# The causal triangle of the wide self-attention maxima: added by VectorE in PSUM instead of by a mask matmul

## The diff under test

For a unit that fills a bank alone (one tile of 384 or 512 keys, on the diagonal), the mask matmul is left out and VectorE adds the same 128 x 128 triangle to the last 128 columns of the bank, in place, before it reduces the bank. `link` counts the add on a semaphore and makes VectorE wait for it. There are 8 such tiles in each of 4 head groups of 4 chunks, 128 in all. Units of several tiles and the masks of the second layer's cross-attention (also line 836) stay as they were.

```diff
-  causal = [(n - P, P, maskw[:, 0:P])] if pt == 0 else []
+  causal = [(n - P, P, maskw[:, 0:P])] if pt == 0 and len(unit) > 1 else []
...
+  if att == "sa" and pt == 0 and len(unit) == 1:
+      diag = bank[:, w - P:w]
+      link(dve.tensor_tensor(diag, diag, maskw[:, 0:P], ALU.add))
   dve.tensor_reduce(dst, src, AX.X, ALU.max).then_inc(s_max_done, 1)
```

## What the kernel has to compute

```python
def _attn(q, k, v, causal):
    s = jnp.einsum('blhd,bmhd->bhlm', q, k)
    if causal:
        mask = jnp.tril(jnp.ones((Lq, Lk), dtype=bool))
        s = jnp.where(mask, s, -jnp.inf)
    p = jax.nn.softmax(s, axis=-1)
    return jnp.einsum('bhlm,bmhd->blhd', p, v)
...
h = _ln(x, ln1_g, ln1_b)
q, k, v = ...                      # projections, rotary position on q and k
a = _attn(q, k, v, causal=True).reshape(Bx, Lx, E)
x = x + (a @ sa_wo + sa_bo)        # then cross-attention, MLP, second layer
```

## Baseline

| what | value |
|---|---|
| time, median of 3 (lowest to highest) | 981.61 us (980.24 to 981.66) |
| the profiled execution's own time, and its span | 980.38 us, 978.6 us |
| TensorE busy, matmuls | 863.2 us (88%), 5140 of them |
| VectorE busy | 588.7 us (60%), 1347 instructions |
| ScalarE busy | 421.0 us (43%) |
| VectorE maxima (line 1059), 496 reduces | 292.4 us, mean 626 ns |
| idle time of VectorE just before a maximum | 167.4 us |
| TensorE's waits for a maximum, line 834 | 14.3 us in 36 waits |

### Its profile

One profiled execution on the slowest core, in us unless ns is written; L12 is line 12 of the kernel. 1 busy time (PEld: TensorE's weight loads), 2 busy tenths in 40 slices (PEclk: granted clock), 3 DMA queues, 4 the chain that ended last, 5 costly groups with the idle time before them and its releaser, 6 DMA issues.

```text
span 978.6 us, 13706 instructions
## 1 busy us (share of the span) xinstructions
PE 863.2 (88%) x5140; PEld 448.2 (46%) x5140; DVE 588.7 (60%) x1347; ACT 421.0 (43%) x822; POOL 75.4 (8%) x84
## 2 busy tenths in 40 slices
PE   3788876999999999879999859999897999999998
PEld 1534442446443553534465325633333564554465
DVE  4868868864678454896657784676227525338500
ACT  1252521552756255534514431367764324435421
POOL 3111100000001100020000011000000000000210
PEclk9988995999999999998999878999998999999999
DMA  8402622001210010340002010102002002001000
GB/s 304 127 23 64 146 107 66 2 1 33 65 35 1 1 55 12 98 130 2 25 10 65 2 34 1 44 1 66 2 23 65 2 1 66 1 23 45 1 22 22
DMA packets 47013, 43.85 MB, mean 45 GB/s; under 512 B 13510, under 2 KB 44386, under 8 KB 46434
## 3 DMA queue, kind: packets, MB, share of 16 engines
q1 hardware_dynamic: 46948, 42.98, 15.3%
HBM read 13.32 MB, written 2.10 MB: 16 GB/s over the span
## 4 chain that ended last, share of the span: by engine, by line
PE 66%; DVE 20%; ACT 7%; issue 3%; DMA 2%; SPq 2%; ACTq 0%; DVEq 0%
PE ps_misc L780 12%; PE ps_exp L797 11%; PE ps_o L909 11%; PE ps_max L834 8%; PE ps_exp L867 6%; DVE mcol L1059 5%; PE ps_chain L759 4%; ACT probs L1145 4%; DVE swap L973 3%; PE ps_chain L767 3%; PE ps_chain L732 2%; PE ps_exp L872 2%; PE ps_misc L917 2%; DVE rot L982 1%; DVE rot L979 1%
## 5 line engine op out<-in xcount | busy, mean ns | idle before, releaser
L1059 DVE TENSOR_REDUCE mcol<-ps_max 128x1 f32<-128x512 f32 (+5 forms) x496 | 292.4, 626 | 167.4 <-PE ps_max L834 94.7
L1145 ACT ACTIVATE probs<-ps_exp 128x512 f32<-128x512 f32 (+3 forms) x544 | 262.3, 521 | 179.3 <-PE ps_exp L872 65.1
L867 PE MATMUL ps_exp<-QA,KA 98*128 98x512 bf16 (+3 forms) x384 | 118.6, 336 | 16.8 <-ACT probs L1145 13.0
L834 PE MATMUL ps_max<-KA,QA 96*128 96x512 bf16 (+3 forms) x384 | 114.5, 347 | 16.5 <-DMA QA<-part 10.1
L780 PE MATMUL ps_misc<-hT,w_up 128*128 128x512 f32 x256 | 123.8, 606 | 5.3 <-ACT hid L1136 2.0
L797 PE MATMUL ps_exp<-w_down,hid 128*128 128x256 f32 x512 | 122.0, 380 | 0.0
L1136 ACT ACTIVATE hid<-ps_misc,col 128x512 f32<-128x512 f32 x64 | 44.0, 687 | 175.5 <-PE ps_misc L780 175.5
L797 PEld LDWEIGHTS ps_exp<-w_down,hid 128*128 128x128 f32 x512 | 96.4, 190 | 30.0 <-issue 16.9
L1194 POOL TENSOR_TENSOR part<-rot,part 128x512 bf16<-128x512 f32 (+1 forms) x36 | 41.5, 1152 | 780.5 <-DVE part L983 780.5
L867 PEld LDWEIGHTS ps_exp<-QA,KA 98*128 98x128 bf16 x384 | 36.3, 98 | 106.3 <-ACT probs L1145 87.7
L909 PE MATMUL ps_o<-probs,V 128*17 128x512 f32 (+3 forms) x768 | 80.8, 496 | 0.9 <-ACT probs L1145 0.6
(11 more groups left out here) (112 smaller groups left out, 971.9 us busy)
## 6 DMA issues: line engine op xcount, KB each, us to landing
QA<-part SPq DMA_DIRECT2D x72, 128.0 KB, 2.4
QC<-part SPq DMA_DIRECT2D x72, 128.0 KB, 2.4
KA<-part SPq DMA_DIRECT2D x48, 128.0 KB, 2.4
xb<-in_x SPq DMA_DIRECT2D x8, 512.0 KB, 4.3
out<-xb SPq DMA_DIRECT2D x4, 512.0 KB, 3.0
KC<-part SPq DMA_DIRECT2D x24, 77.0 KB, 2.2
w_up<-in_fc SPq DMA_DIRECT2D x1, 1024.0 KB, 7.3
w_down<-in_fc SPq DMA_DIRECT2D x1, 1024.0 KB, 8.5
```

Source lines behind the costliest of these rows:

```text
L834: mm = pe.matmul(dst, q, kk, start=True, stop=not causal)
L867: mm = pe.matmul(bank[:, q0:CH], KA[:, g // NT, hh, (g % NT) * P:(g % NT + 1) * P], QA[:, hh, q0:CH], start=True, stop=(r < 0))
L1059: dve.tensor_reduce(dst, src, AX.X, ALU.max).then_inc(s_max_done, 1)
L1145: act.activation(probs[:, n % 2, h, q0:CH], ps_exp[exp_nth[s] % 2][:, q0:CH], ACT.Exp).then_inc(s_exp_done, 1)
```

## Forecast, written ahead of the run

The prediction took TensorE to bound most of the kernel, with 66% of the chain. Adds costing 7 to 13 us and some more, less 5 us for the matmuls, gave 2 to 8 us, likeliest 6: 987.5 us, between 977 and 998.

## Timing with the edit

Run time went up by 0.8%.

The changed kernel takes 988.87 us (median of 4, from 985.78 to 991.13) against 980.92 us before: a ratio of 1.008 with a 95% interval from 1.0047 to 1.0113, so it is slower by about 8 us. The profiled execution took 985.78 us with a span of 984.0 us, 5.4 us more than the span before; its mean granted TensorE clock was 0.957, against 0.953 before.

What follows compares the result with a forecast made beforehand.

Steps and rivals of the forecast that it cites:

- TensorE and VectorE alternate around the maxima: Around the changed maxima the chain passes between the engines; TensorE holds 66% of the whole chain, VectorE 20%, the maxima 5%.
- a mask matmul is worth at most 0.06 us: On the chain a mask matmul holds 0.06 us beyond the scores' matmul; 128 of them give at most 7.7 us.
- 5 us of 7.7: Of at most 7.7 us of TensorE mask matmuls removed, about 5 us gained, with TensorE on 66% of the chain.
- an add takes 0.31 us: Each VectorE add over 128 PSUM columns was priced like linked operations on 16 partitions; 128 adds make 40 us more.
- the share of the adds that reaches the end: Part of the 40 us of VectorE adds that lengthens the kernel: a sixth to a third, 7 to 13 us.
- The third: VectorE's share of the chain, 196 us, against its 588.7 us busy; upper gauge for how much of the adds counts.
- the sixth: The maxima's share of the chain, 49 us, against their 292.4 us; lower gauge for how much of the adds counts.
- The two terms: About 5 us gained from mask matmuls leaving TensorE, and 7 to 13 us lost to the adds on VectorE.
- the net of 6 us: Likeliest slowdown of the whole kernel, in the upper part of 2 to 8 us net, giving 987.5 us.
- The prediction's way to the other side: VectorE's 167.4 us idle before the reduces swallows the adds: 976 us; chance of faster by over 0.2% was 0.24.
- the longer turn of the bank: Where TensorE and VectorE are balanced, it pulls the chain to VectorE, adding "some more" to the 7 to 13 us.

## Looking back

### Why the prediction was right in direction and near in size, and where its terms missed

The main cause: 128 adds on VectorE, about a third of whose time reached the end. With the adds alone, the mask matmuls kept, the kernel took 995.82 us, 14.6 us more than before; with the mask matmuls left out and no add it took 975.36 us, 5.8 us less. The change does both, and took 988.87 us, 7.95 us more.

- That TensorE and VectorE alternate around the maxima, with TensorE ahead on most of the chain, held: TensorE went from 66% to 61% of the chain, VectorE from 20% to 25%, and TensorE's wait for a free bank from 14.3 to 25.9 us.
- That a mask matmul is worth at most 0.06 us, not its busy mean of 226 ns, held: leaving all 128 out gave 5.8 us, 0.046 us each, and between the kernel with both masks and the changed kernel, each against its own runs of before, lie 6.7 us, 0.052 us each. The Trainium skill, "VectorE: DVE Perf Modes", section "The TRN2 errata", puts a matmul of N columns at the larger of 60 and 6 + N cycles of 2.4 GHz, an estimate of 56 ns for 128 columns; the chain's row of 0.06 us agrees. The prediction let 5 us of 7.7 through; 5.8 to 6.7 came by the medians, so this term was a little small.
- That an add takes 0.31 us with its wait held: 0.32 us from the add's start to the reduce's start in the median, 0.29 us of it the instruction. The price was taken from operations on 16 partitions; with 128 it is nearly the same. The Trainium skill, in the same section of "VectorE: DVE Perf Modes", has for an fp32 add of N columns (N + 151) / 0.96 ns, which gives an estimate of 291 ns for 128 columns; the trace has a mean of 292.
- The step that was mis-sized is the share of the adds that reaches the end, put at a sixth to a third, 7 to 13 us. Measured were 14.6 us beside the matmuls and, without them, 5.8 + 7.95 = 13.8 us: 33 to 35% of 128 x 0.324 = 41.5 us. The third, VectorE's chain share over its busy time, came out; the sixth, from the maxima's own rows, was too low. A reason, argued and not shown, is that the adds also take away gaps: the reduces' chain share rose from 5% to 8%.
- The two terms were both low and on opposite sides, so the net of 6 us came near the 7.95 us measured; that nearness is in part luck.
- The prediction's way to the other side was that VectorE's idle time swallows the adds. By its own terms, nearly all of 7.7 us kept, that would be 974 us and not the 976 it wrote. It came true in part. In the MLPs the adds were free: with the adds alone the kernel was 8.45 us behind the kernel before at both ends of the second MLP, and 11.80 us at both ends of the third. Over the whole kernel the adds alone made VectorE busy 35.8 us longer and took some 20 us out of its idle time. The rest found no gap and made the kernel slower.
- The prediction also counted on the longer turn of the bank to pull the chain over to VectorE. It is mainly VectorE's time, not the hold of the bank: an add of the same size behind the bank's release left the kernel at 987.6 us, 12.2 us above the kernel with neither mask (10.5 us in executions of like clock). Nor is it the semaphore wait alone: with no wait behind the add it took 984.92 us, 9.6 us above the kernel with neither mask, and about 5 us above it in executions of like clock. The wait is paid as VectorE's time as well, 0.32 instead of 0.20 us for an add; how much of the loss it makes stays open.

### What to carry to other kernels

Price an operation on a pipelined engine by what it adds on the chain: these matmuls were busy for 226 ns each in the mean and worth about 0.05 us. Before moving work to an engine that is 60% busy, look at its gaps stretch by stretch; where it is without a gap and another engine waits for it, the whole instruction counts, and where it waits for the other engine it is free. An engine's share of the chain over its busy time, here a third, was a good first gauge of what added work would cost; that it holds in other kernels is not shown.

### What the runs showed of the hardware

In these traces a reduce that waits for the add in front of it starts 0.03 us behind the add's end; without a wait it starts 0.08 us ahead of that end. For the 128-column add that is 0.32 against 0.20 us from start to start, in the median. The Trainium skill, "VectorE: DVE Perf Modes", section "The DRAIN you can't avoid", tells of a chain of copies that took as long with a semaphore behind each as with one at the end; the traces here differ from that, and they decide for this pair of instructions.

An add in place in PSUM (median 0.290 us) and one from SBUF to SBUF (0.281 us) took nearly the same; of those from SBUF a few took up to 1.0 us, those in PSUM at most 0.30 us.

Executions of one kernel differ, and in these three kernels the longest shows a lower mean granted clock of TensorE than the shortest. The 12 of the kernel with the add and no wait lay between 977.69 us (clock 0.958) and 992.2 us (0.945), the 23 of the kernel before between 979.49 us (0.951) and 986.99 us (0.946), the four of the changed kernel between 985.78 us (0.957) and 991.13 us (0.947). What sets the clock of an execution was not tried; differences of some 3 us between these medians order nothing.
